# Scan layer: two row products, their splitting, a mean square and half of the first batch's gates at other steps

### Which function is being tuned?

```python
x = x + layernorm(mamba(layernorm(x)))       # the scan layer
x = x + layernorm(moe_block(layernorm(x)))   # 16-head attention, then 8 experts (top 2), both with rmsnorm

def mamba(x):
    xx, res = split(x @ in_w.T, 2)                   # res: the "gate"
    xx = silu(causal_conv4(xx) + conv_b)             # "conv"
    delta, B, C = split(xx @ xproj_w.T, [8, 24])     # "rows"
    delta = softplus(delta @ dt_w.T + dt_b)          # "delta"
    for l in range(1024):                            # per channel d and state n
        h = exp(delta[l] * A) * h + delta[l] * B[l] * xx[l]
        y[l] = sum_n(h * C[l])
    return ((y + xx * D) * silu(res)) @ out_w.T
```

### What does the change do?

Batch 0's four gate products stood at step 0 of its scan; two of them (the first half of the channels) now stand in the head, at its step 15. The products of the rows go from steps 16 and 17 to 17 and 18, the first two of delta from 19 and 20 to 20 and 21, the first softplus from 21 to 22, and DVE's three operations that split the rows from 18, 19 and 20 to 20, 21 and 22. Of the norm behind the first residual (NORM_F) the mean goes from step 14 to 13 and the mean square from 17 to 18, its square on ACT staying at 15, for all batches but the last.

```diff
-            16: (("rows", 0),), 17: (("rows", 1),),
-            19: (("delta", 0, 0),), 20: (("delta", 0, 1),),
+            17: (("rows", 0),), 18: (("rows", 1),),
+            20: (("delta", 0, 0),), 21: (("delta", 0, 1),),
             22: (("delta", 1, 0),), 23: (("delta", 1, 1),),
...
+        GATES_0 = ((-1, 15), (0, 0))
...
-        TURN, ROWS, EARLY = 1, 17, 4
+        TURN, ROWS, EARLY = 1, 18, 4
...
-        SILU_AT, SOFT_AT = 14, (21, 24)
+        SILU_AT, SOFT_AT = 14, (22, 24)
         ADD_1, GATE_1, ADD_0, GATE_0 = 1, 2, 18, 21
-        SPLIT, DU_AT = (18, 19, 20), (25, 28)
+        SPLIT, DU_AT = (20, 21, 22), (25, 28)
...
-        NORM_F = ((14, 15, 17), (13, 14, 16))
+        NORM_F = ((13, 15, 18), (13, 14, 16))
...
-            if b == 0 and s == 0:
-                for at in itertools.product(range(NH2), range(NB)):
-                    yield "gate", 0, at
+            if (b, s) in GATES_0:
+                for c in range(NB):
+                    yield "gate", 0, (GATES_0.index((b, s)), c)
```

### What did one profiled run look like?

One profiled execution on the slowest core, in us unless ns is written; L12 is line 12 of the kernel. 1 busy time (PEld: TensorE's weight loads), 2 busy tenths in 40 slices (PEclk: granted clock), 3 DMA queues, 4 the chain that ended last, 5 costly groups with the idle time before them and its releaser, 6 DMA issues. The chain is left out here.

```text
span 1831.4 us, 20720 instructions
## 1 busy us (share of the span) xinstructions
PE 1674.2 (91%) x7760; PEld 731.5 (40%) x7760; DVE 1420.0 (78%) x2052; ACT 1045.4 (57%) x1317; POOL 509.0 (28%) x290
## 2 busy tenths in 40 slices
PE   5888888998877779899999999999999799999997
PEld 3343443443333322233333333333332356666665
DVE  2779999888899688788888888888885146666655
ACT  3777678778655316566666666666667532222221
POOL 3556777967888652000000000000000000000000
PEclk9899999999999868899999999999999899999999
DMA  2000000100110223311111101111000000000000
GB/s 72 1 1 1 0 1 0 47 0 1 38 35 1 81 40 97 74 27 27 27 28 27 27 27 27 26 26 23 8 2 2 1 1 1 12 7 6 7 6 12
DMA packets 32364, 38.64 MB, mean 21 GB/s; under 512 B 7040, under 2 KB 19592, under 8 KB 32264
## 3 DMA queue, kind: packets, MB, share of 16 engines
q1 hardware_dynamic: 32264, 37.31, 9.0%
HBM read 26.94 MB, written 9.96 MB: 20 GB/s over the span
## 5 line engine op out<-in xcount | busy, mean ns | idle before, releaser
L1305 DVE TENSOR_REDUCE mpiece<-banks 128x1 f32<-128x512 f32 x1024 | 640.2, 683 | 96.2 <-PE banks L1143 93.2
L1271 ACT ACTIVATE probs<-psS 128x1024 f32<-128x1024 f32 x512 | 496.3, 1021 | 243.9 <-PE psS L1159 243.5
L460 POOL TENSOR_TENSOR state<-state,cbc 128x1024 f32<-128x1024 f32 x128 | 316.7, 2483 | 131.1 <-DVE state L877 112.5
L877 DVE TENSOR_TENSOR_SCAN state<-dA,psB 128x1024 f32<-128x1024 f32 x128 | 292.5, 2285 | 6.6 <-issue 2.9
L1169 PE MATMUL banks<-probs,vq 128*32 128x512 f32 x2048 | 274.5, 607 | 0.0
L1143 PE MATMUL banks<-k_stack,q_stack 96*128 96x512 bf16 x768 | 266.5, 387 | 4.3 <-DVE mpiece L1305 4.1
L567 PE MATMUL psY<-state,ident 128*128 128x512 f32 x512 | 254.6, 621 | 14.0 <-POOL state L460 9.9
L1159 PE MATMUL psS<-q_stack,k_stack 128*128 128x512 bf16 x768 | 228.8, 381 | 7.2 <-DMA q_stack<-m_parts 6.5
L1670 ACT ACTIVATE gate<-psA 128x512 f32<-128x512 f32 x128 | 76.3, 597 | 235.8 <-PE psU L1601 235.8
L1085 POOL COPY vq<-v_all 128x256 f32<-128x256 f32 x16 | 6.3, 400 | 647.3 <-PE banks L1169 647.3
L1743 DVE TENSOR_TENSOR hT<-gate,psU 128x512 f32<-128x512 f32 x128 | 87.6, 687 | 110.2 <-ACT gate L1670 109.6
(11 more groups left out here) (227 smaller groups left out, 1680.1 us busy)
## 6 DMA issues: line engine op xcount, KB each, us to landing
q_stack<-scratch SPq DMA_DIRECT2D x108, 64.0 KB
k_stack<-scratch SPq DMA_DIRECT2D x108, 64.0 KB
scratch<-parts SPq DMA_DIRECT2D x36, 128.0 KB
early<-scratch SPq DMA_DIRECT2D x72, 64.0 KB
out<-xs SPq DMA_DIRECT2D x8, 256.0 KB, 2.3
scratch_v<-conv_w SPq DMA_DIRECT2D x6, 256.0 KB, 2.0
v_all<-scratch_v SPq DMA_DIRECT2D x3, 512.0 KB, 4.1
scratch<-attn SPq DMA_DIRECT2D x4, 256.0 KB
```

The lines of the kernel that those rows point to most:

```text
L460: nc.gpsimd.tensor_tensor(state[:, j % STATES, :], state[:, j % STATES, :], cbc[:, j % CSLOTS, :], ALU.mult).then_inc(hc_ready, 1)
L877: nc.vector.tensor_tensor_scan(state[:, j % STATES, :], dA[:, j % SLOTS, :], psB[:, j % 2, :], 0.0, ALU.mult, ALU.add).then_inc(scans, 1)
L1271: nc.scalar.activation(probs[:, u % 2, pair, :], psS[:, pair, :], ACT.Exp, scale=SCALE).then_inc(exp_done, 1)
L1305: nc.vector.reduce_max(mpiece[:, i % 2, n:n + 1], next_slot(), AX).then_inc(slot_emptied, 1)
```

### What were the times without the change?

| what | value |
|---|---|
| time, median of 3 runs (lowest to highest) | 1835.78 us (1832.39 to 1837.68) |
| profiled execution: its time / its span | 1833.22 us / 1831.4 us |
| mean granted TensorE clock | 0.961 |
| busy: PE / DVE / ACT / POOL | 1674.2 / 1420.0 / 1045.4 / 509.0 us |
| DVE scans L877 (trace: first 56.9 us, last 597.0 us) | 2285 ns each |
| DVE products L871 in the scan | 1215 to 1217 ns each |

### Did it help?

Run time stayed within half a per cent, down by 0.28%.

| | us, median | runs, lowest to highest | ratio to before, 95% interval |
|---|---|---|---|
| before | 1836.05 | 6, 1832.39 to 1837.68 | |
| changed | 1830.67 | 6, 1827.66 to 1832.63 | 0.9972 (0.9959 to 0.9985) |

The change makes the kernel 5.4 us faster, 0.28% (by the ratio, of 1835 us, 5.1 us). The profiled pair shows less: 1833.22 us before (span 1831.4) against 1832.40 us (span 1830.6). A trace is one execution; the one of before was a short one of its kernel, the one of after a long one. So the traces tell what happened step by step, and the medians what it is worth. The lines of code stand one lower in the changed kernel (L871 is L872). In the trace of before the last scan starts at 609.7 us, not at 597.0 as the table ahead has it, and ends at 611.99; in that of the changed kernel the last scan ends at 610.28 us.

A forecast was written before the change was run, and what follows sets the result against it. Where the change acts, DVE was taken to set the pace, so only its waits could be saved: 1835.8 - 3.2 (first step) - 6 (steps 13 to 24) = 1826.6, say 1827 us, range 1819 to 1835.

The forecast's parts named there:

- Two gate products fewer at the first step: Batch 0's first scan step: half of the gates' 6.38 us on PE leaves, within DVE's 3.76 us wait; 3.2 us off.
- the head does not pay: Head, before the row products: two gates fit in PE's 3.97 us idle time, ACT copies them meanwhile; cost about nothing.
- 9.8 us of waits leave: Steps 13 to 24: waits for the rows' copy (6.4 us) and square (3.4 us) go, part returns; 6 us counted on.
- The way to the other side: Row waits return as waits for B, ACT falls behind 2.15 us in three batches: 1839 us; slower by over 0.3%, chance 0.08.
- sum of 9 us: Whole kernel: 3.2 us at the first step and 6 us in steps 13 to 24 off 1835.8, giving 1826.6 us.

### Why the prediction came close and where it missed

The change brought 5.4 us (1836.05 to 1830.67 us, ratio 0.9972, interval 0.9959 to 0.9985; by the ratio 5.1 us), where 9 were forecast. **The main cause of the gain is what was named, DVE's waits in the middle steps of three batches; what kept it from being 8 us is a cast that moving the split put behind a GpSimd instruction.** With the cast put back right behind the scan and everything else of the change kept, the kernel took 1826.91 us, by the ratio 8.1 us less than before; the moved steps alone, with the cast there, took 5.3 us off and the two gate products alone 2.2. Which of the moved steps brings how much was not measured one by one.

- *Two gate products fewer at the first step take 3.2 us off, half of what the four hold PE, and the head does not pay.* The place was right, the term too large: DVE's first wait fell from 3.76 to 1.79 us, by 2.0. The two products that stay are the slow half. They run at a granted clock of 0.50 (1.2 GHz) and take 3.78 us of the former 6.38, so 2.6 us leave, not 3.2; and the turn of the next batch's input and the spread of B behind them, which ran at 1.00 before (0.61 and 0.60 us), now run at 0.50 (1.06 and 1.05 us). By the times, the gates alone were worth 2.2 us (ratio 0.9988, 0.9979 to 0.9996). In the head they ran in PE's idle time, which went from 3.97 to 2.25 us ahead of the row products. But the head runs by the same tables as the scan, and the moved steps cost something there, which was not priced: the first softplus now stands behind three of delta's products in the place of two, and the stretch from the end of the row products to the first product of the scan takes 13.4 to 15.2 us in the five traces with moved steps (14.6 in that of the change, where from 46 us on these products run at a granted clock of 0.50), 13.25 us in the three without.
- *9.8 us of waits leave, 3.8 come back at the spread of B, 6 us stay.* The sum held in the traces, the way only in part. The waits for ACT's copy of the rows (6.4 us) and for the square (3.4 us) are gone. The waits for the spread of B at steps 18 to 20 rose from 9.0 us (5.39, 1.23 and 2.39 in the three batches) to 12.7 us (2.82 + 1.72, 2.80 + 0.77, 3.56 + 1.07), 1.6 us of waits at step 17 are new, and two waits of 0.85 us at step 14 left: 9.8 - 3.7 - 1.6 + 1.7 = 6.2 us. But the square's wait came back whole: in batch 1 the waits of steps 17 and 18 went from 2.92 us (1.69 + 1.23) to 3.58 (0.78 + 2.80), in batch 2 from 4.07 to 4.34. They are not behind row products: the 0.78 us read as a wait for ACT's decay, which ends at 267.06 us ahead of the scan of 267.14, and the 2.80 us stand behind PE's wait of 4.22 us for ACT's copy of C, while the row product now comes later. What stays as gain in these two batches is the wait for the rows' copy (2.15 us, now 0.77 and 1.07) and step 14. By the times, the moved steps alone, with the cast right behind the scan, were worth 5.3 us (ratio 0.9971, 0.9960 to 0.9982).
- *The step that failed: the moved operations were taken at their old durations.* The sum had only waits in it. The cast between the split's two subtractions went from 0.66 to 2.85 us in each of three batches, 6.6 us in all, since at step 21 it stands behind the gate product; GpSimd's product has started by then and the cast ends 0.55 us after it. In the trace this is more than the 6.2 us saved: batches 1 and 2 gained nothing (0.2 us less and 0.3 us more), and batch 0 took 4.0 us less, most of it from its first step and from the larger saving of waits there. By the times the long cast cost 3.0 us in the changed kernel (8.1 against 5.1), 4.4 us in the moved steps alone (5.3 against 0.9), and 2.6 us when the kernel before was made to run its cast behind the gate product (ratio 1.0014, 1.0006 to 1.0023). That the times show less than 6.6 us has a reason in part. In batches 0 to 2, where the casts are, the traces show 5.5 us for the first of these comparisons, 3.5 for the second and 5.9 for the third; the last batch, which has no such cast, takes part of it back: with the short cast it took 1.6 us more in the first and 5.7 us more in the second (where one of its gate products took 4.00 us and not 1.20), and with the long cast 2.9 us less in the third. Why its length moves so stays open.
- *The way to the other side: the waits return in full at the spread of B, and ACT falls behind at the delta products that now follow one another.* Neither happened: 3.7 us came back there, not 6.4, and no new wait for ACT's decay or softplus appeared at steps 20 to 24. What worked against the change was another mechanism.
- *The chances.* 0.66 for faster by over 0.3% was too sure for a sum of 9 us with an unpriced move in it: 0.28% came out, just within the 0.3% that had been given 0.26. The 1830.67 us lie inside the range of 1819 to 1835, but the gain is a little over half of the sum, and the loss at the casts was not in it: that it did not eat more of the gain is luck.

What stays open: how much of the gain comes from the gates together with the steps. Alone they measured 2.2 and 0.9 us, together 5.1 and, measured again, 5.7.

### What carries over to other kernels?

When an operation is moved, its duration moves with its neighbours: look up what runs on GpSimd at the new place, and whether the operation starts ahead of it or behind it. A short VectorE operation that contends with a GpSimd instruction released by the same event does better directly behind that event, where the GpSimd instruction has time to spare; here the swap of two neighbouring VectorE operations was worth 3 us, more than half of what the whole change brought. Waits that are taken away at a busy stretch come back in part at the next wait on the same engine; here 5.3 of 11.5 us did (3.7 us at the spread of B and 1.6 us at the scan of step 17, of 9.8 us at the rows and the square and 1.7 us at step 14). A table of steps that also drives the head moves the head's work too: price both places.

### What did the runs show of the hardware?

A VectorE operation can wait for more than one GpSimd instruction. The gate product at step 2 of the last batch takes 1.2 us in the other batches, but here 4.04 us before the change and 3.98 to 4.03 us in six other traces of this case. Before the change, timelines of DVE, then of GpSimd:

```profile
491.68 4.04 DVE L794 TENSOR_TENSOR sres<-xx,sres 128x1024 f32<-128x1024 f32 x1
```

```profile
491.15 1.17 POOL L450 TENSOR_TENSOR parts<-soft,parts 128x512 bf16<-128x512 f32 x1
492.26 2.37 POOL L460 TENSOR_TENSOR state<-state,cbc 128x1024 f32<-128x1024 f32 x1
```

It starts within one GpSimd operation and ends 1.09 us behind the next one (494.63, 495.72 us): between two that follow closely it did not get in. In the trace of the moved steps alone GpSimd was free at that moment, and the order turned round:

```profile
491.67 1.20 DVE L795 TENSOR_TENSOR sres<-xx,sres 128x1024 f32<-128x1024 f32 x1
```

```profile
489.95 1.16 POOL L451 TENSOR_TENSOR parts<-soft,parts 128x512 bf16<-128x512 f32 x1
491.90 3.19 POOL L461 TENSOR_TENSOR state<-state,cbc 128x1024 f32<-128x1024 f32 x1 [0.79 <-DVE state L878]
```

So whether this product costs 1.2 or 4 us hangs on fractions of a microsecond upstream. That execution, with 129.5 us for the last batch in the place of 133.7, took 1830.14 us, and the twelve of that kernel lie between 1830.02 and 1838.22 us; that this is what spreads them was not shown.
